# A graph network layer and a routed attention block: the middle phase rewritten with folded weights

**Profiler page.** One profiled execution on the slowest core, in us unless ns is written; L12 is line 12 of the kernel. 1 busy time (PEld: TensorE's weight loads), 2 busy tenths in 40 slices (PEclk: granted clock), 3 DMA queues, 4 the chain that ended last, 5 costly groups with the idle time before them and its releaser, 6 DMA issues. The chain is left out here.

```text
span 2099.0 us, 51361 instructions
## 1 busy us (share of the span) xinstructions
PE 1842.4 (88%) x21676; PEld 1103.8 (53%) x21676; DVE 1423.2 (68%) x3047; ACT 886.3 (42%) x1504; POOL 677.3 (32%) x730
## 2 busy tenths in 40 slices
PE   5999999999238888888888883899999999999999
PEld 2666666666225555555555552455555555555554
DVE  5787777777477888888888873744455555554444
ACT  3545545544145565656565641422222232222221
POOL 3565666565453454445444511000000000000000
PEclk9999999999568999999999997899999999999999
DMA  3121221210400110011001004111111111112200
GB/s 98 53 73 43 68 73 43 68 58 18 141 16 17 47 46 31 32 53 40 32 31 58 20 16 157 49 56 46 46 46 45 45 45 45 45 45 67 69 16 31
DMA packets 86595, 106.37 MB, mean 51 GB/s; under 512 B 22901, under 2 KB 85882, under 8 KB 86394
## 3 DMA queue, kind: packets, MB, share of 16 engines
q1 hardware_dynamic: 86394, 103.46, 15.2%
HBM read 65.70 MB, written 37.75 MB: 49 GB/s over the span
## 5 line engine op out<-in xcount | busy, mean ns | idle before, releaser
L885 ACT ACTIVATE mlp_act<-mlp_u_ps,mlp_u_bias,mlp_u_scale 128x512 f32<-128x512 f32 x192 | 149.3, 777 | 519.0 <-PE mlp_u_ps L1074 519.0
L963 DVE TENSOR_SCALAR mlp_act_high<-mlp_act,mlp_act_scale 128x512 f16<-128x512 f32 x192 | 93.3, 486 | 356.2 <-ACT mlp_act L885 283.2
L1091 PE MATMUL mlp_y_ps<-mlp_w_high,mlp_act_high 128*128 128x384 f16 x768 | 250.4, 326 | 1.7 <-DVE mlp_w_low L955 1.7
L1093 PE MATMUL mlp_y_ps<-mlp_w_high,mlp_act_low 128*128 128x384 f16 x768 | 250.4, 326 | 0.0
L1092 PE MATMUL mlp_y_ps<-mlp_w_low,mlp_act_high 128*128 128x384 f16 x768 | 250.4, 326 | 0.0
L1072 PE MATMUL mlp_u_ps<-mlp_zT_high,mlp_w_high 128*128 128x512 f16 x576 | 219.0, 380 | 0.0
L1073 PE MATMUL mlp_u_ps<-mlp_zT_low,mlp_w_high 128*128 128x512 f16 x576 | 218.8, 380 | 0.0
L1074 PE MATMUL mlp_u_ps<-mlp_zT_high,mlp_w_low 128*128 128x512 f16 x576 | 218.8, 380 | 0.0
L840 POOL TENSOR_SCALAR mlp_minus_mean<-mlp_mean_var 128x4 f32<-128x4 f32 x16 | 3.7, 234 | 661.3 <-DVE mlp_mean_var L928 661.3
L965 DVE SCALAR_TENSOR_TENSOR mlp_act_low<-mlp_act,mlp_act_scale,mlp_act_high 128x512 f16<-128x512 f32 x192 | 144.3, 751 | 6.9
L278 POOL TENSOR_TENSOR gnn_scores<-gnn_scores,gnn_row_max 128x768 f32<-128x768 f32 x64 | 94.3, 1474 | 164.0 <-DVE gnn_row_max L477 164.0
(11 more groups left out here) (333 smaller groups left out, 5440.6 us busy)
## 6 DMA issues: line engine op xcount, KB each, us to landing
gnn_x_in<-in_x_dram SPq DMA_DIRECT2D x16, 768.0 KB, 4.5
x_dram<-gnn_x_out SPq DMA_DIRECT2D x16, 768.0 KB, 3.9
mix_x_in<-x_dram SPq DMA_DIRECT2D x16, 768.0 KB, 4.6
h_dram<-mix_h_out SPq DMA_DIRECT2D x16, 768.0 KB, 4.4
mlp_h_in<-h_dram SPq DMA_DIRECT2D x16, 768.0 KB, 4.4
mlp_x_in<-x_dram SPq DMA_DIRECT2D x16, 768.0 KB, 7.0
out_dram<-mlp_out SPq DMA_DIRECT2D x16, 768.0 KB, 8.2
mlp_w_staging<-in_L_ffn_W_dram SPq DMA_DIRECT2D x6, 768.0 KB, 8.6
```

What stands on the lines that cost most here:

```text
L885: s_.activation(act32[:, c % 2, :], u_ps[c % BANKS][:], ACT.Gelu, bias=ubias[:, c:c + 1], scale=us[:, 0:1]).then_inc(gelu_done, 1)
L1091: mm(y, ah[:, c % RING, tk], w2h[:, c, :], start=c == 0, stop=False)
L1093: last = mm(y, al[:, c % RING, tk], w2h[:, c, :], start=False, stop=c == FC - 1)
```

**Old kernel.**

| | before |
| --- | --- |
| median of three runs | 2100.76 us |
| profiled execution | 2100.75 us, span 2099.0 us |
| TensorE matmul busy (PE) | 1842.4 us, 88% |
| VectorE busy (DVE) | 1423.2 us, 68% |
| ScalarE busy (ACT) | 886.3 us, 42% |
| GpSimd busy (POOL) | 677.3 us, 32% |
| mean granted TensorE clock | 0.953 of full speed |

**Reference program.**

```python
x = x + gnn(layernorm(x), adj, ...)
hidden = layernorm(x)                      # (128, 64, 384)
normed = ln(hidden, g1, b1)                # a second normalisation, with gain and bias
scores = sigmoid(normed @ Wr + br)         # one number for each node
idx = top_k(-scores, 10)                   # 10 nodes of each graph take attention
q, k, v = normed @ Wq + bq, normed @ Wk + bk, normed @ Wv + bv   # 12 heads of 32
attn_out = softmax(q k^T / sqrt(32)) v @ Wo + bo
w = scores / (sum(scores) + 1e-6)
pooled = w @ normed                        # one row for each graph
mix_out = (normed + scores[..., None] * pooled[:, None, :]) @ Wm + bm
h = hidden + where(mask, attn_out, mix_out)
n2 = ln(h, g2, b2)
x = x + h + gelu(n2 @ W1 + bf1) @ W2 + bf2
```

**Modification.** The normalised rows are split and used without gain and bias. The weights are multiplied by g1 when they are split, and b1 times each weight, computed once on TensorE, goes into bias vectors. Both normalisations take their factors from one pass of statistics. The low part of the rows moves from GpSimd to VectorE, and the logits, before dots on VectorE, are one-column products on TensorE. The rows that are put back are accumulated into the same PSUM bank as the mixing product, with two matmuls a tile in place of three, and one VectorE operation finishes a tile. A PSUM read of the queries and of the context covers 32 partitions by 240 elements, and four of these take the place of twelve reads of 32 by 80 (queries) and of six reads on each of two engines (context). Comparisons use 64 columns in place of 128. The setup loads eight vectors as columns, one element at a time, and has a longer chain of small operations. VectorE now runs `rows_low` ahead of `lists` at the end of a step, and TensorE runs `nT_of(nx, 0)` and `picked(s)` ahead of the first `scatter(prev, 0)`.

```diff
+            for n, t in enumerate((g1, b1, wr, bq, bk, bv, bo, bm)):
+                sp.dma_start(vcol[:, n, :], t.rearrange("(k p) -> p k", p=P), allow_slow_non_contiguous=True)\
+                    .then_inc(vec_in, 16)
...
-            def times_g1(s):
-                for t in range(TILES):
-                    pool.wait_ge(z_done, TILES * s.i + t + 1)
-                    g.tensor_tensor(n32[:, t, :], n32[:, t, :], grow[:], ALU.mult).then_inc(zg_done, 1)
...
-            def low(s):
-                for t in range(TILES):
-                    pool.wait_ge(nh_done, TILES * s.i + t + 1)
-                    g.tensor_tensor(nl[:, s.par, t, :], n32[:, t, :], nh[:, s.par, t, :], ALU.subtract)\
-                        .then_inc(nl_done, 1)
...
-            def second_norm(s, t):
...
-                    act.wait_ge(rstd_done, 2 * s.i + 2)
-                    reach(act, nl_done, TILES * s.i)
-                    reach(act, dot_done, TILES * s.i)
-                s_.activation(n32[:, t, :], h0[:, s.par, t, :], ACT.Identity, bias=nmr[:, t:t + 1],
-                              scale=rstd[:, t:t + 1]).then_inc(z_done, 1)
...
+            def z_high(s, t):
+                act.wait_ge(h0_done, TILES * s + t + 1)
...
+                    reach(act, ns_done, s - 2)
+                s_.activation(zh[:, s % NB, t, :], h0[:, s % 4, t, :], ACT.Copy, scale=r2[:, t:t + 1])\
+                    .then_inc(zh_done, 1)
...
-            def scattered(s, t):
-                act.wait_ge(t_done, TILES * s.i + t + 1)
-                reach(act, mg_done, TILES * s.i + t - 1)
-                s_.activation(tT[:, t % 2, :], T[:, 0:D], ACT.Copy, scale=tdown[:, 0:1]).then_inc(te_done, 1)
...
+            def ctx_high(s):
+                act.wait_ge(pv_done, s + 1)
+                reach(act, e_done, s)
+                for n in range(4):
+                    of, to = own_block(n)
+                    s_.copy(to(cxh), of).then_inc(cxh_done, 1)
+            def rows_high(s):
+                act.wait_ge(e_done, s + 1)
+                reach(act, t_done, TILES * s)
+                s_.activation(eh[0:ROWS, :], ring[1][0:ROWS, 0:D], ACT.Copy, scale=irho[0:ROWS, 0:1]).then_inc(eh_done, 1)
...
-            def dot(s):
-                for t in range(TILES):
-                    dve.wait_ge(n_done, TILES * s.i + t + 1)
-                    reach(dve, dot_done, TILES * s.i + t)
-                    v.tensor_tensor_reduce(out=dots[:], in0=n32[:, t, :], in1=wrow[:], scale=1.0, scalar=0.0,
-                                           op0=ALU.mult, op1=ALU.add, accum_out=lg[:, t:t + 1]).then_inc(dot_done, 1)
-                dve.wait_ge(dot_done, TILES * (s.i + 1))
-                v.tensor_scalar(lgb[:], lg[:], brcol[:, 0:1], None, ALU.add).then_inc(lgb_done, 1)
...
+            def z_low(s, t):
+                dve.wait_ge(zh_done, TILES * s + t + 1)
+                v.scalar_tensor_tensor(out=zl[:, s % NB, t, :], in0=h0[:, s % 4, t, :], scalar=r2[:, t:t + 1],
+                                       in1=zh[:, s % NB, t, :], op0=ALU.mult, op1=ALU.subtract).then_inc(zl_done, 1)
...
+            def logits(s):
+                dve.wait_ge(log_done, s + 1)
+                reach(dve, sexp_done, s)
+                v.tensor_scalar(lgb[:], T[:, LOG:LOG + TILES], wrs[:, 1:2], lgc0[:, 0:1], ALU.mult, ALU.add)\
+                    .then_inc(lgb_done, 1)
+                dve.wait_ge(lgb_done, s + 1)
+                v.tensor_scalar(lgc[:], lgb[:], LOGIT_TOP, LOGIT_LOW, ALU.min, ALU.max).then_inc(lgc_done, 1)
+                dve.wait_ge(lgc_done, s + 1)
+                reach(dve, r_done, s)
+                v.tensor_tensor(diag[:], spot.unsqueeze(1).to_broadcast([P, TILES, NODES]),
+                                lgc[:].unsqueeze(2).to_broadcast([P, TILES, NODES]), ALU.mult).then_inc(diag_done, 1)
...
             def compare(s):
-                dve.wait_ge(r_done, s.i + 1)
-                for t in range(TILES):
-                    rt = Y[:, P * t:P * t + P]
-                    v.scalar_tensor_tensor(out=cmp_[:, t, 0, :], in0=rt, scalar=lgc[:, s.par, t:t + 1], in1=same,
-                                           op0=ALU.is_lt, op1=ALU.mult)
-                    last = v.scalar_tensor_tensor(out=cmp_[:, t, 1, :], in0=rt, scalar=lgc[:, s.par, t:t + 1],
-                                                  in1=less, op0=ALU.is_equal, op1=ALU.mult)
-                last.then_inc(cmp_done, 1)
+                dve.wait_ge(r_done, s + 1)
+                lc = lgc[:].unsqueeze(2).to_broadcast([P, TILES, NODES])
+                v.tensor_tensor(cmp_[:, :, 0, :], R3, lc, ALU.is_lt)
+                v.tensor_tensor(cmp_[:, :, 1, :], R3, lc, ALU.is_equal).then_inc(cmp_chain, 1)
+                dve.wait_ge(cmp_chain, 2 * s + 1)
+                v.tensor_tensor(cmp_[:, :, 1, :], cmp_[:, :, 1, :],
+                                less.unsqueeze(1).to_broadcast([P, TILES, NODES]), ALU.mult).then_inc(cmp_chain, 1)
...
             def lists(s):
...
+                v.tensor_scalar(den[:], T[:, SUM:SUM + TILES], 1e-6, None, ALU.add)
                 ln(v.tensor_reduce(rank[:], cmp_[:].rearrange("p t a c -> p t (a c)"), AX_X, ALU.add))
+                reach(dve, ns_done, s)
+                reach(dve, cT_done, s)
+                v.tensor_tensor(gh[:, :, 0:PICKS], iota.unsqueeze(1).to_broadcast([P, TILES, PICKS]),
+                                rank[:].unsqueeze(2).to_broadcast([P, TILES, PICKS]), ALU.is_equal)
                 v.reciprocal(rden[:], den[:])
                 ln(v.tensor_scalar(keep[:], rank[:], float(PICK), None, ALU.is_ge))
...
-            def merge(s, t):
-                dve.wait_ge(m_done, TILES * s.i + t + 1)
-                dve.wait_ge(te_done, TILES * s.i + t + 1)
-                reach(dve, h_done, TILES * s.i + t - 1)
-                v.scalar_tensor_tensor(out=mg[:, t % 2, :], in0=MX[t % 2][:, 0:D], scalar=acol[:, s.par, t:t + 1],
-                                       in1=tT[:, t % 2, :], op0=ALU.mult, op1=ALU.add).then_inc(mg_done, 1)
...
+            def ctx_low(s):
+                for n in range(4):
+                    dve.wait_ge(cxh_done, 4 * s + n + 1)
+                    of, to = own_block(n)
+                    last = v.tensor_tensor(to(cxl), of, to(cxh), ALU.subtract)
+                last.then_inc(cx_done, 1)
+            def rows_low(s):
+                dve.wait_ge(eh_done, s + 1)
+                v.scalar_tensor_tensor(out=el[0:ROWS, :], in0=ring[1][0:ROWS, 0:D], scalar=irho[0:ROWS, 0:1],
+                                       in1=eh[0:ROWS, :], op0=ALU.mult, op1=ALU.subtract).then_inc(el_done, 1)
+            def finish(s, t):
+                dve.wait_ge(t_done, TILES * s + t + 1)
+                if t == 0:
+                    reach(dve, h_st[s % 2], 16 * (s // 2))
+                v.scalar_tensor_tensor(out=hb[:, s % 2, t, :], in0=MX[t % 2][:, 0:D], scalar=d1[:, 0:1],
+                                       in1=h0[:, s % 4, t, :], op0=ALU.mult, op1=ALU.add).then_inc(h_done, 1)
...
             def body(s):
...
+                if norm:
+                    z_low(ah, 2)
+                if proj:
                     kv_low(nx, 5)
-                if main:
-                    context(s)
+                if norm:
+                    z_low(ah, 3)
+                if main:
+                    ctx_low(s)
+                if proj:
+                    kv_low(nx, 6)
+                if main:
+                    rows_low(s)
                 if proj:
                     lists(nx)
-                if main:
-                    rows(s)
-                if proj:
-                    kv_low(nx, 6)
...
+            for n in (Q, K, V, M):
+                last = v.tensor_scalar(gs[:, n, :], vcol[:, G1, :], cs[:, n:n + 1], None, ALU.mult)
+            link(last)
+            v.tensor_copy(gs[:, O, :], cs[:, O:O + 1].to_broadcast([P, KC])).then_inc(fold_done, 1)
...
             def picked(s):
-                pe.wait_ge(rank_done, s.i + 1)
-                reach(pe, e32_done, s.i)
+                pe.wait_ge(rank_done, s + 1)
+                reach(pe, cx_done, s)
                 for t in range(TILES):
                     for k in range(KC):
                         f = slice(P * k, P * k + P)
-                        out = X[:, P * k + SLOT * t:P * k + SLOT * t + SLOT]
-                        last = three(out, nh[:, s.par, t, f], nl[:, s.par, t, f], gh[:, t, :], gl[:, t, :], True, True)
+                        at = SL * (TILES * k + t)
+                        mm(X[:, at:at + SL], zh[:, s % NB, t, f], gh[:, t, :], start=True, stop=False)
+                        mm(X[:, at:at + SL], zl[:, s % NB, t, f], gh[:, t, :], start=False, stop=False)
+                        last = mm(X[:, at + PICKS:at + SL], zh[:, s % NB, t, f], gl[:, t, :], start=False, stop=True)
                 last.then_inc(ns_done, 1)
...
+            def log_of(s):
+                pe.wait_ge(nTe_done, KC * (s + 1))
+                reach(pe, rank_done, s)
```

(176 more changed lines are left out.)

798 lines of the change are left out of this document (335 added, 463 removed).

**Forecast.** VectorE and TensorE were taken to hold each other up in the middle phase, with TensorE alone setting the pace afterwards. 2101 us less 80 us from the steps plus 13 us of setup gave 2034 us, range 2003 to 2068.

**Effect.** The edit saved 3.4% of the run time.

The changed kernel takes 2032.05 us (2030.06 to 2033.37) against 2102.41 us of the kernel before (medians of four executions each): ratio 0.9663, interval 0.9646 to 0.968. Its profiled execution took 2032.23 us with a span of 2030.4 us.

What follows compares the result with a forecast made beforehand.

Steps and rivals of the forecast that it cites:

- VectorE's amount of work: Middle phase: VectorE drops from 34.9 us busy a step to about 25 us, so TensorE alone sets the pace.
- the lower clock behind that wait: Middle phase: TensorE waits 3.1 us each step for the rows' low part, then runs at a lower clock, 0.94 over the stretch.
- The pace, 35.8 us a step: Middle phase: a step falls from about 40.8 us to 35.8 us, gaining 16 x 5 = 80 us.
- 33 us of work for TensorE: Middle phase: TensorE, busy 34 us in 40.7 us, needs perhaps 33 us a step after savings and 36 added logit products.
- The wait for the lists: Middle phase: the picking product stands some 2.5 us for the lists, in place of the old 3.1 us wait.
- The setup: Before the middle phase: element-wise loads and a long chain of operations make it an estimated 13 us longer.

**Why the prediction was right, and where its reasons were not.**

**The main cause.** The changed kernel is faster above all because GpSimd no longer works beside VectorE. That alone is enough for a gain of this size, and the prediction does not have it. In the kernel before, GpSimd made sixteen operations of 128x384 a step (about 1 us each), and VectorE's operations on SBUF data stretched beside them: 0.79 to 0.88 us for 128x4 elements, 1.24 us for the context's low part. With only GpSimd's operations cut to 32 columns, and every other instruction as before, these take 0.14 to 0.22 us and 0.56 us, the step goes from 40.79 to 36.54 us, and the kernel from 2102.07 to 2023.87 us; the whole change reaches 2032.05 us. The other way round, 16 GpSimd operations on data that nobody reads, put back into each step of the changed kernel cost 32.5 of its 70 us. With that load the changed kernel is still 36 us faster than the kernel before, so the rest of the change has a part too where GpSimd is busy; the load stretched fewer of VectorE's operations there (1.7 us a step, against 4.2 us that the cut took away).

The Trainium skill ("SBUF — State Buffer", section "Who interferes with whom") says that GpSimd and a VectorE operation that reads two SBUF inputs, or runs in a two-port mode, share a pair of ports, and that the later one blocks fully until the other has ended. The trace agrees: an operation of 0.15 us grows by 0.7 us and ends within 0.02 us of the GpSimd operation beside it, and the low part of the values, with PSUM as an input, keeps 0.61 us beside GpSimd. Which operations ran in a two-port mode no run here shows.

**VectorE's amount of work.** The prediction's step was: VectorE drops from 34.9 to about 25 us a step, so TensorE sets the pace. VectorE did drop, to 23.1 us. But with 6.4 us a step taken from VectorE in the kernel before, and GpSimd left at work, the step lost only 1.28 us. What counted was the run of VectorE at the end of a step, from the context to the rows, for which TensorE waited 3.1 us; most of the trimmed work lay elsewhere. The prediction read the lower clock behind that wait rightly: the granted clock was 0.54 for 3.7 us or more of every step, and 1.00 over the steady stretch after the change. It did not ask why 128x4 elements took 0.8 us.

**The pace, 35.8 us a step against 37.06 measured.** The sum was 33 us of work for TensorE and 2.5 us of waiting for the lists, which left 0.3 us for every other wait. The work is 33.2 us a step in the trace and the wait for the lists 2.1 us. What the sum lacks are two waits that TensorE has besides: 1.5 us a step for the low part of the values and 0.4 us for the turned rows. That the work came out at 33 us is partly luck, for it holds a cost that the sum does not name, in the score products (queries times keys). The change narrowed their weights from 128 columns to 120, and 72 of them went from 2.0 us to 3.9 us a step; with 128 columns read again they begin 0.029 us apart in place of 0.055, and the changed kernel takes 2011.41 us. The Trainium skill ("TensorE: Matmul & The Clock Gate", section "Weight-path perf modes — Fast Weight Load (FWL) and DoubleRow") states that the fast load needs 128 weights of a type other than float32; the two pitches agree.

**The wait for the lists.** TensorE's wait for them, now that they come after the rows' low part, was foreseen as 2.5 us and measured as 2.1 us. It is the largest part that the change gives back: with the lists put ahead of the rows' low part, as they were, the changed kernel takes 1995.09 us.

**The setup.** The prediction put it 13 us longer, for its element-wise loads and its longer chain. It did not grow. From the start of GpSimd's last result of the phase before to the first key product it took 58.3 us (543.4 to 601.7) and takes 53.4 us (546.7 to 600.1). The eight element-wise loads landed in 2.2 to 4.5 us each, and TensorE's longest wait there before the change, 54.1 us for GpSimd's low part of the first rows, is gone. With the shorter first steps the first context comes 11.7 us earlier. So 80 us gained and 13 us lost were in truth 55.9 and 11.7 us gained: two errors of about 25 us cancelled in 2034 us, which is luck.

**What stays open.** How the gain divides between a quiet GpSimd and the rest of the change is not settled: a quiet GpSimd is worth 78 us in the kernel before and 32.5 us in the changed one, and the rest of the change gains 36 us beside the loaded GpSimd and loses some 8 us beside the quiet one (2032.05 against 2023.87 us). TensorE's own savings are not needed for it: with GpSimd's work cut alone, TensorE does all that it did before. How much of the 23.1 us on VectorE still matters once GpSimd is quiet was not tried by itself; GpSimd's cut alone gave a shorter step (36.54 us) than the whole change, which has the wait for the lists and the narrow weights against it.

**What to carry to other kernels.**

When a VectorE operation on a few elements takes several times its usual duration, look at what GpSimd does at that time before counting operations: if its end falls on the end of a GpSimd operation, taking GpSimd's elementwise work away can be worth more than trimming VectorE. An engine's busy total says little where another waits for one run of it; find the run that ends last, and put what the waiting engine needs first at its head. Where products are as small as these, with 64 columns of data, try weights of 128 columns, even if the extra rows are thrown away.

**What the runs showed that was not expected.**

- A score product with 120 columns of weights costs 0.055 us, with 128 columns 0.029 us: eight columns less make it dearer.
- The same wait of 2.1 us for the lists left the granted clock at 1.00 in 12 of 13 steps of the changed kernel; once the score products ahead of it were shorter, a lower clock followed it in ten of 13 steps (0.73 and 0.64 in two windows of one).
- Sixteen GpSimd operations a step whose data nobody reads lengthen a step of 37.06 us by 2.39 us.
